# VectorE operands moved from SBUF to PSUM in a recommendation tower

### Which function is being tuned?

```python
e = stack([tbl_n[ids[:, n]] for n in range(26)], axis=1)      # 2048 x 26 x 64
x = layer_norm(dense @ Wd.T, gd, bd)                          # dense: 2048 x 256
y = layer_norm(einsum('bnd,ed->bne', e, Ws), gs, bs)
y = layer_norm(einsum('bne,pn->bep', y, Wsi), gsi, bsi)
T = concatenate([x[:, None, :], swapaxes(y, 1, 2)], axis=1)   # 33 vectors of 128
Z = einsum('bnd,bmd->bnm', T, T)                              # lower triangle kept
z = layer_norm(Z[lower] @ Wl.T, gl, bl)[:, :384]
h = relu(concatenate([z, dense], axis=1) @ W_top1 + b_top1)
h = relu(h @ W_top2 + b_top2)
out = h @ W_top3
```

### What was edited?

Four VectorE operations read one operand from PSUM in place of SBUF. The reciprocal of the rows' deviation is written into `prod_bank`, and the row scaling reads it there; so TensorE's next product into that bank waits for the scaling and not for the product's reader. ScalarE copies the high part of the dense input into `prod_bank`, and the low part is formed from that copy; both dense parts move from the third to the first quarter of a tile. ScalarE copies Wsi into `tower_bank`, from which the fold weights are made. The mean of Wl is written into `tower_bank` before it is subtracted.

```diff
 def g_product(q):
                 pe.wait_ge(turned_out, q + 1)
-                await_(pe, prod_done, q)
+                await_(pe, emb_scaled, q)
                 if m == 0:
                     pe.wait_ge(x_done, i + 1)
+                if m == 1:
+                    pe.wait_ge(dense_split, i + 1)
...
+            act.wait_ge(s_wsi_ready, 1)
+            act.activation(tower_bank[:, 0:CH * PR], wsi_sb.rearrange("p k q -> p (k q)"), ACT.Copy).then_inc(s_wsi_copy, 1)
             x_root(0)
             x_scale(0)
...
-                if m == 2 and i < TILES:
+                if m == 0 and i < TILES:
                     act.wait_ge(dense_got[i % 2], 16 * (i // 2 + 1))
                     act.activation(by_residue(dense_hi[:, :, samples(i)]), from_sample(dense_in[i % 2][:]),
                                    ACT.Copy).then_inc(dense_high, 1)
+                    act.wait_ge(dense_high, i + 1)
+                    act.wait_ge(emb_scaled, q + 1)
+                    act.activation(prod_bank[:, 0:KD * P].rearrange("p (k b) -> p k b", b=P), dense_hi[:, :, samples(i)],
+                                   ACT.Copy).then_inc(dense_copy, 1)
...
-            dve.tensor_tensor(fold_w[:], wsi_sb.unsqueeze(2).broadcast_to([P, CH, SPAN, PR]),
+            dve.wait_ge(s_wsi_copy, 1)
+            wsi_copy = tower_bank[:, 0:CH * PR].rearrange("p (k q) -> p k q", q=PR)
+            dve.tensor_tensor(fold_w[:], wsi_copy.unsqueeze(2).broadcast_to([P, CH, SPAN, PR]),
                               owner_sb.unsqueeze(3).broadcast_to([P, CH, SPAN, PR]), ALU.mult).then_inc(s_fold_ready, 1)
...
-                centre(wl_sb[:], mean_d[:], O)
+                mean_ps = tower_bank[:, 0:RK]
+                link(dve.tensor_reduce(mean_d[:], wl_sb[:], AX.X, ALU.add))
+                link(dve.tensor_scalar(mean_ps, mean_d[:], 1.0 / O, None, ALU.mult))
+                link(dve.tensor_tensor(wl_sb[:], wl_sb[:], mean_ps.unsqueeze(2).broadcast_to([P, RK, O]), ALU.subtract))
...
                     dve.wait_ge(std1_done, q + 1)
-                    dve.reciprocal(rstd1[:, c, :], std1[:, c, :]).then_inc(rstd1_done, 1)
+                    rstd1 = prod_bank[:, 0:2 * len(CG[m])].rearrange("p (k h) -> p k h", h=2)
+                    dve.reciprocal(rstd1, std1[:, c, :]).then_inc(rstd1_done, 1)
                     dve.wait_ge(rstd1_done, q + 1)
                     await_(dve, fold_done, q - 2)
                     dve.tensor_tensor(emb_n[:, c, :, :], emb[i % 2][:, c, :, :],
-                                      rstd1[:, c, :].unsqueeze(3).broadcast_to([P, len(CG[m]), 2, D]),
+                                      rstd1.unsqueeze(3).broadcast_to([P, len(CG[m]), 2, D]),
                                       ALU.mult).then_inc(emb_scaled, 1)
...
-                if m == 2 and i < TILES:
-                    dve.wait_ge(dense_high, i + 1)
+                if m == 0 and i < TILES:
+                    dve.wait_ge(dense_copy, i + 1)
                     dve.tensor_tensor(by_residue(dense_lo[:, :, samples(i)]), from_sample(dense_in[i % 2][:]),
-                                      by_residue(dense_hi[:, :, samples(i)]), ALU.subtract).then_inc(dense_split, 1)
+                                      by_residue(prod_bank[:, 0:KD * P].rearrange("p (k b) -> p k b", b=P)),
+                                      ALU.subtract).then_inc(dense_split, 1)
```

More of the change, by code:

```diff
@@ L163, in build_tower @@
         prod = sb("prod", [P, CH, 2, D])
-        var1, std1, rstd1 = (sb(n, [P, CH, 2]) for n in ("var1", "std1", "rstd1"))
+        var1, std1 = (sb(n, [P, CH, 2]) for n in ("var1", "std1"))
         emb_n = sb("emb_n", [P, CH, 2, D])
@@ L190, in build_tower @@
                              "gramw"))
-        s_wsi_ready, s_wsum_ps, s_fold_ready, s_wd_ready, s_bias = (
-            sem(n) for n in ("wsi_ready", "wsum_ps", "fold_ready", "wd_ready", "bias_ready"))
+        s_wsi_ready, s_wsi_copy, s_wsum_ps, s_fold_ready, s_wd_ready, s_bias = (
+            sem(n) for n in ("wsi_ready", "wsi_copy", "wsum_ps", "fold_ready", "wd_ready", "bias_ready"))
         s_mix_ready, s_mix_ps, s_wl_ready, s_b1_ps, s_w1_ready, highs, parts = (
@@ L199, in build_tower @@
             sem(n) for n in ("x_made", "x_sq", "x_std", "x_rstd", "x_scaled", "x_done"))
-        dense_high, dense_split = sem("dense_high"), sem("dense_split")
+        dense_high, dense_copy, dense_split = sem("dense_high"), sem("dense_copy"), sem("dense_split")
         var1_done, std1_done, rstd1_done, emb_scaled = (
```

### What does the profiler show before the change?

How to read it: one execution, slowest core, us unless ns; L and a number is a source line. 1 busy time by engine, 2 the same in 40 slices (tenths; PEclk the granted TensorE clock), 3 DMA queues, 4 the chain that set the end, 5 groups by cost and what they waited for, 6 DMA issues and landing times.

```text
span 588.2 us, 19031 instructions
## 1 busy us (share of the span) xinstructions
PE 492.0 (84%) x8007; PEld 367.2 (62%) x8007; DVE 391.3 (67%) x674; ACT 317.7 (54%) x807; POOL 409.3 (70%) x420
## 2 busy tenths in 40 slices
PE   0487879998898898888888898988888898988875
PEld 0445556766667675766667675767667676766554
DVE  3778897777577675777576775767576775767610
ACT  1225655646566655656556655557565665556532
POOL 5787877777777777777777777777777777775000
PEclk9988899999999999999999999999999999999998
DMA  8011222222222222222222222222222222222100
GB/s 318 22 23 36 47 50 61 49 53 52 60 46 58 49 56 50 52 52 50 56 50 58 46 55 49 58 48 50 55 49 59 46 58 47 50 44 48 23 18 1
DMA packets 64984, 31.67 MB, mean 54 GB/s; under 512 B 45058, under 2 KB 57603, under 8 KB 64644
## 3 DMA queue, kind: packets, MB, share of 16 engines
q0 software_dynamic: 13312, 13.66, 10.9%
q1 hardware_dynamic: 51156, 13.80, 10.8%
q10 hardware_dynamic: 432, 3.01, 1.3%
HBM read 25.16 MB, written 5.25 MB: 52 GB/s over the span
## 4 chain that ended last, share of the span: by engine, by line
POOL 55%; issue 18%; PE 12%; DVE 7%; ACT 5%; DMA 2%; POOLq 0%; SPq 0%; ACTq 0%
POOL emb L280 55%; PE tower_bank L404 2%; DMA ids_sb<-in_ids 2%; PE tower_bank L384 2%; PE prod_bank L330 2%; DVE var L752 1%; PE y_banks L360 1%; ACT square L568 1%; PE gram_bank L430 1%; PE tower_bank L414 1%; DVE var L733 1%; DVE prod L730 1%; PE fold_bank L341 1%; ACT h_t L590 1%; ACT fold_hi L602 1%
## 5 line engine op out<-in xcount | busy, mean ns | idle before, releaser
L280 POOL DMA_INDIRECT emb<-in_table,ids_sb x390 | 379.7, 973 | 118.9 <-issue 118.0
L505 ACT ACTIVATE std<-var,eps 128x32 f32<-128x32 f32 (+2 forms) x128 | 39.8, 311 | 155.0 <-DVE var L733 118.2
L730 DVE TENSOR_TENSOR prod<-prod_bank,emb 128x512 f32<-128x512 f32 (+1 forms) x64 | 37.8, 591 | 117.2 <-PE prod_bank L330 98.1
L341 PE MATMUL fold_bank<-fold_w,emb_n 128*128 128x192 f32 (+4 forms) x512 | 85.4, 311 | 11.9 <-DVE emb_n L747 11.6
L341 PEld LDWEIGHTS fold_bank<-fold_w,emb_n 128*128 128x128 f32 x512 | 78.4, 193 | 15.6 <-DVE emb_n L747 10.7
L752 DVE TENSOR_REDUCE var<-square 128x32 f32<-128x1024 f32 x64 | 78.1, 1220 | 10.5 <-ACT square L568 4.6
L725 DVE TENSOR_TENSOR tt<-y_banks,rstd 128x1024 f32<-128x1024 f32 x64 | 77.9, 1217 | 0.6
L330 PE MATMUL prod_bank<-gram_w,emb_t 128*128 128x128 f32 x416 | 64.0, 295 | 10.7 <-ACT emb_t L530 9.3
L371 PEld LDWEIGHTS gram_bank<-tt 128*32 128x32 f32 x4096 | 47.4, 110 | 32.5 <-issue 28.8
L330 PEld LDWEIGHTS prod_bank<-gram_w,emb_t 128*128 128x128 f32 x416 | 53.9, 199 | 22.0 <-ACT emb_t L530 21.9
L568 ACT ACTIVATE square<-y_banks 128x1024 f32<-128x1024 f32 x64 | 64.3, 1005 | 1.7 <-PE y_banks L360 1.7
(11 more groups left out here) (139 smaller groups left out, 965.5 us busy)
## 6 DMA issues: line engine op xcount, KB each, us to landing
emb<-in_table,ids_sb POOLq DMA_INDIRECT x390
bounce<-gram_s SPq DMA_DIRECT2D x64, 80.0 KB
pairs<-bounce SPq DMA_DIRECT2D x256, 20.0 KB
dense_in<-in_dense_t SPq DMA_DIRECT2D x16, 128.0 KB
wl_sb<-in_wl ACTq DMA_DIRECT2D x1, 1280.0 KB, 6.9
w_sb<-in_w ACTq DMA_DIRECT2D x1, 1280.0 KB, 10.5
w_sb<-in_w SPq DMA_DIRECT2D x1, 512.0 KB, 11.4
emb<-in_table,first_sb POOLq DMA_INDIRECT x26
```

The source lines that it names most:

```text
L280: pool.indirect_dma_start(emb[i % 2][:, k, h, :], None, table[:, :], bass.IndirectOffsetOnAxis(ap=at, axis=0)).then_inc(gathered[i % 2][m] ...
L341: mm = pe.matmul(fold_bank[:, c * PR:(c + width) * PR], merged(emb_n[:, k:k + 1, :, :]), fold_w[:, k, s0:s0 + width, :].rearrange("p s q - ...
L730: dve.tensor_tensor(merged(prod[:, c, :, :]), prod_bank[:, 0:len(CG[m]) * P], merged(emb[i % 2][:, c, :, :]), ALU.mult).then_inc(prod_done, 1)
```

### How long did it take before?

| what | before |
|---|---|
| median of 3 runs | 591.67 us (589.79 to 593.31) |
| profiled execution: its time, its span | 590.02 us, 588.2 us |
| busy: TensorE, VectorE, ScalarE, GpSimd | 492.0, 391.3, 317.7, 409.3 us |
| gathers of tiles 1 to 15 (L280) | 390, busy 379.7 us, mean 973 ns |
| gathers of tile 0 (L280) | 26, busy 29.4 us, mean 1132 ns |
| two gathers during the low parts of Wl and W1 (L715) | 3.45 and 3.13 us |
| row scaling (L747) | 64, busy 38.0 us, mean 593 ns |
| product with the rows (L730) | 64, busy 37.8 us, mean 591 ns |
| dense low part (L766), pairs low part (L774), one of each | 0.52 and 0.76 us |

### Did it help?

New time over old: 0.9838, so faster.

The changed kernel takes 581.19 us, median of 4 runs (580.0 to 582.14), against 590.73 us for the kernel before in the same measurement: a ratio of 0.9838, 95% interval 0.9814 to 0.9863, or 9.5 us. The prediction was 582.3 us.

What follows compares the result with a forecast made beforehand. GpSimd's back-to-back gathers were taken to bound the kernel. Savings of 2.2 (fold weights), 2.4 (Wl) and 5 us (the rest) sum to 9.6 us off their end; forecast 582.3 us, 579 to 587 in 8 of 10 cases.

Steps and rivals of the forecast that it cites:

- GpSimd's gathers set the end: Gathers run back to back from 4.68 to 541 us, 0.94 us each plus 0.30 gap; longer gathers move the end.
- the tail behind the last gather stays: After the last gather, the remaining work to the kernel's end was forecast to stay; no size given.
- The two setup operations: Fold weights and Wl centring: gathers of 3.18 and 3.37 us fall to 0.94, saving 2.2 and 2.4 us.
- The 5 us for the loop: Of some 8.7 us remaining stretch, mostly row scaling including 16 dense low parts of about 0.5 us, 5 us taken as saved.
- 18 us as the stretch of all gathers: 416 gathers busy for 409 us would take 391 at 0.94 us each, so about 18 us is stretch.
- The sum: Fold weights 2.2, Wl 2.4 and the loop's 5 us: 9.6 us off the gathers' end.
- The dense low parts: 16 VectorE operations of about 0.5 us, counted with row scaling in the 5 us saved.
- TensorE's slack covers the faster gathers: TensorE waits 20.6 us for gathers between 130 and 500 us; that slack was to cover the faster gathers.
- The slower end that the prediction named: Dense copies delay ScalarE's square root, VectorE's scaling and TensorE beyond 2 us a tile: about 596 us; slower given 0.04.

### Why was the prediction right?

**The main cause.** A gather of this kernel is held while VectorE works on two tensors in SBUF, and the gathers, back to back from 4.8 to 531 us, set the end. The change gave four such operations an operand in PSUM (one of them, the dense low part, had held gathers for 0.1 us only), and the gathers are done 9.2 us earlier (531.1 against 540.3 us), the kernel 9.5 us (581.19 against 590.73). Shown by the same 1.2 us product added to every quarter: with both operands in SBUF the gathers were busy for 35.4 us more than with one in PSUM, and the kernel took 617.5 us against 594.3.

**That GpSimd's gathers set the end** held. No other engine got clearly less to do (busy before and after: VectorE 391.3 and 391.5 us, ScalarE 317.7 and 323.4, TensorE 492.0 and 487.2 with the same 8007 matmuls), and the chain that ended last runs through gathers and the gaps around them for some 73% of the span before and 70% after. The other engines are behind the gathers for longer than before, though: in the changed kernel a tile takes 31.3 us until about 290 us and only then the gathers' 32.5.

**That the tail behind the last gather stays** did not quite hold: it took 47.9 us in the profiled execution before and 49.2 in the one after. The difference lies in one place, the 60 matmuls of the last tile's first hidden layer: 4.97 us at a mean granted clock of 0.69 before, 6.25 us at 0.54 after, where the same 60 of the tile ahead took 3.5 us at 1.00 in both. The two levels of that clock are 1.2 and 2.4 GHz, so after the change nearly all of the stretch ran at the lower one. In both kernels TensorE had run for only 0.56 us of the 3.6 us ahead of it. So these 1.3 us come from the clock and not from the gathers.

**The two setup operations, priced at 2.2 and 2.4 us**, were worth that on the gathers: 3.18 and 3.37 us became 0.94. With those two alone changed the kernel took 586.7 us against 590.7, 4.0 us less (2.7 to 6.1).

**The 5 us for the loop** came out at about 4.6, in part by luck. The prediction took 18 us as the stretch of all gathers; it was 16.5, because a gather that nothing holds takes 0.944 us and not 0.94, 1.7 us over 416. So 7.2 us and not 8.7 were left for row scaling, dense and pairs low parts and the rest, but more of them than forecast lay on what the change moved: row scalings held gathers for 5.5 us, with 24 of the 64 long enough to show; dense low parts for 0.1; pairs low parts for 1.1. The 5 us had been shared out by VectorE's busy time, as if the operations fell on gathers at random. They do not: in the kernel before, from about 230 us on, a tile takes 32.9 us, which is the time of its 26 gathers, so an operation meets them at nearly the same moment in every tile. The whole 5.6 us of the first two went, and about 1.0 us came back elsewhere: the pairs' low parts, which the change leaves alone, went from 1.1 to 1.6 us, and some setup operations met a gather's start that they had missed. With the row scaling alone changed, dense low parts went from 0.1 to 2.1 us, and the kernel took 588.0 us against 590.7, a gain of 2.7 us and not 5.5.

**The sum**, 9.6 us off the gathers' end, measured 9.2. Taken from 591.67 us it gives 582.1; the forecast of 582.3 has 0.2 us for which it names no term.

**The dense low parts**, which the prediction counted into those 5 us by their 16 times 0.5 us of VectorE, had held gathers for 0.1 us: with the dense parts moved alone the kernel took 590.3 us against 590.7. What they are worth beside the other three was not settled: with them put back the changed kernel took 582.8 us, ratio 0.9863 (0.983 to 0.9896), which holds the ratio with them, 0.9838.

**That TensorE's slack covers the faster gathers** held, and half of it is used: its waits for gathers from 130 to 500 us fell from 20.6 to 10.1 us. The slower end that the prediction named, dense copies delaying the loop, did not come. How near the limit is, the pace of the tiles tells: 31.3 us while the other engines catch up, 32.5 by the gathers, so about 1.2 us a tile are left. The added 1.2 us product a quarter, with an operand in PSUM, took them: a tile then took 32.45 us without any wait of TensorE for gathers from 130 to 500 us, and the kernel 594.3 us, though its gathers ended at 529.7 us.

The Trainium skill, "SBUF — State Buffer", section "Who interferes with whom", says that a VectorE instruction with two SBUF inputs contends with a GpSimd instruction that reads SBUF, and that one with at most one SBUF input does not, outside VectorE's 2-port performance modes. The traces agree, for gathers whose row numbers lie in SBUF: 3.18 us under the fold weights from SBUF, 0.94 with one operand in PSUM.

### What carries over to other kernels?

When GpSimd issues gathers back to back, look for gathers that are longer than the rest and for the VectorE operation that ends some 0.82 us before they do; an operand moved to PSUM costs VectorE nothing here (593 and 587 ns for the row scaling) and sets the gather free; the copies into PSUM cost ScalarE some 5.7 us of busy time (317.7 to 323.4), which did not show at the end. Price such a change by the stretch of the gathers read one by one, not by VectorE's busy time, and count a small part as given back, because the moved schedule makes other operations meet the gathers. Then look at the next limit: here TensorE's waits for gathers halved, and what more the gathers could give is bounded by the loop of the other engines, 31.3 us a tile against the gathers' 32.5.

### What did the runs show of the hardware?

Only one moment of a gather is sensitive. These are lines of the kernel before, of VectorE and then of GpSimd:

```profile
319.46 0.76 DVE L774 TENSOR_TENSOR pairs_lo<-pairs,pairs_hi 128x640 f16<-128x640 f32 x1
```

```profile
319.01 0.94 POOL L280 DMA_INDIRECT emb<-in_table,ids_sb  x1 [0.30 <-issue]
320.26 0.94 POOL L280 DMA_INDIRECT emb<-in_table,ids_sb  x1 [0.30 <-issue]
```

A product of two SBUF tensors that starts 0.45 us into a gather, and ends before the next one starts, lengthens neither, and is not longer itself. One that is already running some 0.1 us after the gather's start holds it, and the gather then ends about 0.82 us after the operation does: 16.06 + 3.18 = 19.24 against 15.68 + 2.75 = 18.43 for the fold weights, 306.01 + 1.65 = 307.66 against 305.63 + 1.21 = 306.84 for the added product. A free gather lasts 0.94 us, so its sensitive moment is 0.94 - 0.82 = 0.12 us after its start. Counted over the kernel before: of 27 gathers with a row scaling running at that moment 24 are longer than 0.96 us, and of 59 meetings of a row scaling with another part of a gather none is. Of 83 gathers with a product running at that moment that has an operand in PSUM (L725, L730), none is longer either.

It is not two tensors alone. After the change a gather of 1.29 us (46.16) lies on a product of one SBUF tensor with a scalar per partition, written back to SBUF, four of them in 1.68 us, or 0.42 us each for 128x512, where a product of two tensors of that size takes 0.69. The reduction over Wl, one SBUF tensor and 2.82 us long, holds none. Why those scalar products hold a gather and the reduction does not, no run here separates.
